# One buffer instead of two for the first expert weight in a fused attention and mixture-of-experts layer

### Which function is being tuned?

```python
W1e = w1.reshape(D, E, W).transpose(1, 0, 2)      # D = 1024, E = 8, W = 1024
W2e = w2.reshape(E, W, D)
h = jnp.einsum('td,edw->etw', xf, W1e)
a = jnp.square(jax.nn.relu(h))
y = jnp.einsum('etw,ewd->etd', a, W2e)
out = jnp.einsum('etd,te->td', y, cw)             # cw: gates, zero outside the top 2
...
x = _layernorm(x + ffn(x))
```

### Which lines change?

`w1e` has one buffer. The load of the next expert's W1 waits for the last W1 matmul of the current expert, h(e,1). W2 keeps its two buffers. The matmuls, their order and the bytes that are loaded are the same; the tile takes 16 KB less per partition, and nothing else uses them.

```diff
-    w1e = psb("w1e", [128, 2 * NCH * 1024], BF16)
+    w1e = psb("w1e", [128, NCH * 1024], BF16)
...
     def stream_w1(e):
         ldb()
-        sl = e % 2
-        if w_free[sl] is not None:
-            p.wait("gpsimd", *w_free[sl])
-        dma("gpsimd",
-            w1e[:, sl * NCH * 1024:(sl + 1) * NCH * 1024].rearrange("p (c n) -> p c n", n=1024),
+        if w_free[0] is not None:
+            p.wait("gpsimd", *w_free[0])
+        dma("gpsimd", w1e.rearrange("p (c n) -> p c n", n=1024),
             w1.rearrange("(c p) n -> p c n", p=128)[:, :, e * 1024:(e + 1) * 1024],
             s_ld, writes=[_h(w1e)])
...
-                        lhs = w1e[:, (e % 2) * NCH * 1024 + kc * 1024 + hdc * 128:
-                                  (e % 2) * NCH * 1024 + kc * 1024 + hdc * 128 + 128]
+                        lhs = w1e[:, kc * 1024 + hdc * 128: kc * 1024 + hdc * 128 + 128]
...
             if e + 1 < E:
-                h_mm_done[e] = v_h_last
-                pu = h_mm_done.get((e - 1) % E)
-                w_free[(e + 1) % 2] = (s_pe, pu) if pu is not None else None
+                w_free[0] = (s_pe, v_h_last)
                 v_w1 = stream_w1(e + 1)
         h_done[Hh] = v_h_last
-        h_mm_done[E - 1] = v_h_last
-        pu = h_mm_done.get(E - 2)
-        w_free[0] = (s_pe, pu) if pu is not None else None
+        w_free[0] = (s_pe, v_h_last)
```

### What did one profiled run look like?

How to read it: one execution, slowest core, us unless ns; L and a number is a source line. 1 busy time by engine, 2 the same in 40 slices (tenths; PEclk the granted TensorE clock), 3 DMA queues, 4 the chain that set the end, 5 groups by cost and what they waited for, 6 DMA issues and landing times.

```text
span 3330.6 us, 43501 instructions; the slowest of 8 cores (3311.8 to 3330.6 us)
## 1 busy us (share of the span) xinstructions
PE 2778.2 (83%) x13600; PEld 1288.6 (39%) x13600; DVE 1505.0 (45%) x2794; ACT 786.0 (24%) x1379; POOL 89.4 (3%) x127
## 2 busy tenths in 40 slices
PE   3578778878887499899969989987989996999992
PEld 1246345534542134344413434432434442344440
DVE  0001534353336445455555545555545555555545
ACT  1134344334533111111121111121111112111111
POOL 1000000000000000000000000000000000000000
PEclk9789788878887699999979989987999996999995
DMA  3420100110100275325334334431723533344401
GB/s 53 64 32 14 26 8 20 26 17 13 23 20 13 62 128 88 65 51 98 55 76 102 68 60 76 76 62 42 151 51 57 96 57 71 76 77 76 76 1 51
DMA packets 98764, 189.71 MB, mean 57 GB/s; under 512 B 3256, under 2 KB 11448, under 8 KB 98544
## 3 DMA queue, kind: packets, MB, share of 16 engines
q0 software_dynamic: 77744, 153.38, 27.0%
q1 hardware_dynamic: 20800, 33.56, 2.9%
HBM read 315.05 MB, written 25.17 MB: 102 GB/s over the span
## 4 chain that ended last, share of the span: by engine, by line
PE 75%; DVE 8%; DMA 5%; issue 4%; ACT 4%; DVEq 2%; ACTq 1%; POOL 0%; POOLq 0%; SPq 0%
PE ps_y L894 26%; PE ps_h L1070 26%; PE ps_mm L401 10%; PE ps_mm L551 4%; PE ps_f L225 3%; DVEq L49 2%; DMA xbt<-xs 2%; PE ps_s L445 2%; DVE y_acc L926 1%; ACT wbe L503 1%; ACT ln2scr L932 1%; DVE otok L1018 1%; ACTq L49 1%; DVE ln2t L1006 1%; DVE ln2bc L941 1%
## 5 line engine op out<-in xcount | busy, mean ns | idle before, releaser
L894 PE MATMUL ps_y<-a_sb,w2e 128*128 128x512 bf16 x4096 | 910.0, 383 | 31.2 <-DVE y_acc L903 31.2
L1070 PE MATMUL ps_h<-r1n_ps,w1e 128*128 128x512 bf16 x4096 | 916.2, 385 | 8.1 <-ACT t1u L1077 7.9
L1077 ACT ACTIVATE t1u<-ps_h 128x512 bf16<-128x512 f32 x512 | 305.6, 597 | 1384.9 <-PE ps_h L1070 1338.5
L894 PEld LDWEIGHTS ps_y<-a_sb,w2e 128*128 128x128 bf16 x4096 | 403.1, 99 | 528.4 <-issue 57.0
L1070 PEld LDWEIGHTS ps_h<-r1n_ps,w1e 128*128 128x128 bf16 x4096 | 399.8, 99 | 509.6 <-issue 54.9
L906 DVE TENSOR_TENSOR y_acc<-y_acc,ps_y 128x512 f32<-128x512 f32 x448 | 307.7, 687 | 394.7 <-PE ps_y L894 393.2
L1082 DVE TENSOR_TENSOR t1u<-t1u,ps_gb 128x512 bf16<-128x512 bf16 x256 | 176.2, 688 | 202.3 <-ACT t1u L1077 196.7
L1082 DVE TENSOR_TENSOR t1u<-t1u,ps_b 128x512 bf16<-128x512 bf16 x256 | 176.1, 688 | 178.4 <-ACT t1u L1077 176.5
L1086 DVE TENSOR_TENSOR a_sb<-t1u 128x512 bf16<-128x512 bf16 x512 | 217.7, 425 | 47.7 <-issue 0.9
L551 PE MATMUL ps_mm<-k_sb,wot_sb 128*128 128x512 bf16 x512 | 142.4, 446 | 30.5 <-DVE pscr L522 20.8
L225 PE MATMUL ps_f<-wxt_sb,wp_sb 128*128 128x512 bf16 x384 | 88.6, 395 | 83.6 <-DMA wxt_sb<-wqt 47.8
(11 more groups left out here) (153 smaller groups left out, 1668.5 us busy)
## 6 DMA issues: line engine op xcount, KB each, us to landing
w1e<-w POOLq DMA_DIRECT2D x32, 2048.0 KB, 13.2
w2e<-w POOLq DMA_DIRECT2D x32, 2048.0 KB, 15.6
out<-otok SPq DMA_DIRECT2D x8, 2048.0 KB, 7.2
xbt<-xs POOLq DMA_DIRECT2D x32, 256.0 KB, 3.9
r1n_hbm<-r1n_stg SPq DMA_DIRECT2D x8, 1024.0 KB, 5.4
r1n_ps<-r1n_hbm SPq DMA_DIRECT2D x4, 2048.0 KB, 17.4
wp_sb<-wp POOLq DMA_DIRECT2D x1, 2048.0 KB, 16.6
wxt_sb<-wqt POOLq DMA_DIRECT2D x1, 2048.0 KB, 17.4
```

What stands on the lines that cost most here:

```text
L894: En.matmul(o[:], l, r, start=a, stop=b),
L1070: En.matmul(o[:], l, r, start=a, stop=b),
L1077: va = p.do("scalar", lambda En, o=t1, i_=role.t: En.activation(o, i_[:], AF.Relu), reads=[_h(role.t)], writes=[_h(t1u)], inc=s_act)
```

### What were the times without the change?

| | before |
|---|---|
| median time, 3 runs | 3331.55 us (3329.78 to 3767.28) |
| profiled execution, its own time | 3332.14 us |
| its span on the slowest core (core 1) | 3330.6 us |
| spans of the 8 cores | 3311.8 to 3330.6 us |
| TensorE busy | 2778.2 us (83%) |
| W2 matmuls (y, line 894), 4,096 | 910.0 us busy |
| W1 matmuls (h, line 1070), 4,096 | 916.2 us busy |
| VectorE busy | 1505.0 us (45%) |
| ScalarE busy | 786.0 us (24%) |
| W1 loads, 32 | median 13.2 us to landing |
| W2 loads, 32 | median 15.6 us to landing |

### What happened to the run time?

Slower: a run takes 1.3% more time than it did.

With one buffer for W1 the kernel took 3374.02 us (median of 8 runs), 1.0127 times the time before (95% interval 1.0112 to 1.0141): 1.3% slower, which is within 2%. Ratios here, and the ranges quoted for the experiments, leave out runs in which one die was disturbed; plain medians contain them (before, for example, 3350.25 us over its 8 runs).

The account below looks back on a forecast made before the run. TensorE was taken to bound the expert stage; a 0.5 us median stall, taken as 0.9 us on average, at 25 exposed reloads adds 22 us, for 3354 us, most likely 3335 to 3405, with 0.80 for within 2%.

Parts of the forecast that it names:

- the direction, the place and the budget: Expert stage: nothing gets faster, only 31 W1 load starts move, with a budget of 13.5 us against a median landing of 13.2.
- the old lead: Expert stage before: a W1 load issued at 2111.24 us serves the block after the next W1 block, tens of microseconds later.
- 0.9 us on average: Expert boundaries: TensorE's stall per exposed W1 reload, 0.5 us at the median, more where loads collide; 25 x 0.9 is 22 us.
- the 25 boundaries: Of 31 W1 reloads, 3 hide behind the second layer norm and 3 behind the router; 25 are exposed.
- issue and wake-up: After a W1 load lands: some 0.8 us more before the waiting engine goes on, so 14.0 against 13.5 us.
- The rival of the prediction: W1 loads of all cores coincide and take 15.6 us: stall 2.9 us, 25 times 73, 3404 us; over 2% slower, chance 0.18.
- so short a gap should leave the clock alone: TensorE behind a W1 stall: clock unchanged; only longer stalls cost extra, as 276 ns a matmul behind a 5.13 us gap.

### Why was the prediction right on the verdict, and where its sum failed?

**The main cause.** The kernel is 1.3% slower because a W1 load that was issued some 67 us ahead of its use is now issued about 13.4 us ahead, the time of one W2 block; wherever the load takes longer, TensorE, which bounds the expert stage, stands still. The lead before is that of a load issued at 2111.24 us on core 1; the first block that reads it is, by the order in the code, the third W1 block behind it:

```profile
2178.10 13.99 PE L1070 MATMUL ps_h<-r1n_ps,w1e 128*128 128x512 bf16 x64
```

On the slowest core TensorE stood 35.4 us, and 8.7 us more went into matmuls at the lower clock behind the long waits, 44.1 of a difference of 43.8 us. With both buffers kept and only the late wait put in, the kernel took 3373 to 3374 us as well; with a wait one W1 block earlier it took 3330 to 3334, ratio to before 1.0000 (0.9989 to 1.0011).

**Right: the direction, the place and the budget.** The prediction said that nothing gets faster, that only the start of the W1 loads moves, and that about 13.5 us would be set against a landing of 13.2. The trace shows 13.35 us from issue to the moment when TensorE wants the weights (issue at 2631.92, first matmul at 2645.78, of which 0.51 waiting), and a median landing of 13.4. The time lay inside its range of 3335 to 3405 us, and within 2% as it held likeliest. One reading was off without harm: it took the old lead for that to the second W1 block behind the issue, and it was the third.

**Wrong in size: "0.9 us on average", 25 times, 22 us.** The prediction took one stall for each of the 25 boundaries between experts at which nothing hides the load. Measured were 35.4 us of waiting, 1.4 per boundary, and hardly any boundary was average. Nine of the 25 held 33.8 us, the other 16 together 1.6. The 0.8 us that the prediction counted for issue and wake-up was too much (0.24 us from landing to the first matmul in the chain of waits): a load that lands in about 13 us, as the undisturbed ones do, just fits in 13.35. The other part of the loss, 8.7 us of slower matmuls, stood in no term of the sum. The prediction took a margin that is nearly nil and multiplied it; what mattered was the tail of the landing times.

**Missed: the core's own slice load.** At two of the 25 boundaries the next pass's tokens are loaded at the same moment as W1 of expert 2. These two cost 17.6 us of waiting and about 5.4 of slower matmuls (16.70 and 16.64 us for blocks of 13.97), half of the loss. With the slice load put behind the W1 load the two waits fell to 4.7 us and the kernel took 3361 to 3363. The code showed it: both loads are issued at the end of expert 1. The prediction looked at one expert boundary and took it for all. The Trainium skill (DMA: Bandwidth & Descriptors, Issuing engines are not separate DMA queues) says that loads issued from different engines run on the same 16 DMA engines and interleave. This trace agrees, with 20.85 us for the W1 load beside the slice load and 12.6 for the quickest.

**Half seen: collisions between cores.** The rival of the prediction had all W1 loads take 15.6 us, "now all at the same point of every core", for 3404 us. That happened to half of the cores, for a quarter of the stage. Of each pair of neighbours (cores 0 and 1, 2 and 3, and so on) one ends 25 to 32 us behind the other. In the first pass the late core 3 had a median W1 landing of 15.2 us against 12.9 on its neighbour, core 2, and waited 16.2 us, with some 4.5 us more in two slow blocks; in the second pass, behind the slice load, its W1 loads landed in 12.6 to 13.2 us. With the W2 reloads left out, the slowest core waited 4.2 us in the first pass, and the late cores ended only 10 to 20 us behind. The gaps fit two loads end to end with W2 (W1 about 13 us and W2 13.5, 26 to 27 together, an estimate from the landings) and one without. So it seems that contention pushed the cores apart until their loads no longer met, and that the loss stopped far short of 73 us for this reason; the fall of the landings is measured, the reason is argued. The core that the page showed before had a median W1 landing of 13.2 us; five of the other seven had 15.2 to 16.7 us in the expert stage, and the trace of before shows it.

**Wrong: "so short a gap should leave the clock alone".** It holds for the short ones: blocks behind waits of 0.87 and 1.26 us took 13.97 us. But the waits were not all short. Behind 4.43 and 7.74 us the granted clock was 0.50, the lower level, at first (5 us of it behind the longer wait), and the blocks took 16.7 us. The four slow blocks of the slowest core took 9.8 us together above 13.97 each; over all W1 matmuls the difference to before is 8.7 us, a fifth of the loss. No single length divides the two cases: a block behind 2.63 us took 13.97 us, and with the slice load moved one behind 2.17 us took 15.66.

**What stays open.** That the late core is held by its neighbour's loads rather than by those of all cores rests on the spans, which differ by pairs; no run isolated it. Nor did a run isolate what holds the rest of 2 us at each of the two slice boundaries once the slice load had been moved.

### What carries over to other kernels?

When a prefetch loses lead, compare the new lead with the slow end of the landing times and not with their median, at every kind of boundary and on every core: a lead of 13.4 us against a median of 13.4 cost almost nothing at 16 boundaries and 33.8 us at nine. Look for other transfers of the same core that start at the same moment, and move those that have slack. A full second buffer isn't needed for its size but for its lead; here one more W1 block of lead (27 us in place of 13, with both buffers kept) gave everything back.

### What did the runs show of the hardware that was not expected?

A W1 load takes 12.6 us at the least, up to 18.3 with no other load of its own core under way (core 0, first pass), and 20.9 to 22.9 beside a 2 MB load of its own core (core 3). Halving its bytes took the landing to 9 to 12 us at the median only, not to half. The two cores of a pair drift apart by themselves: in the first pass and at the start of the second the late one (core 3) waits 0.9 to 4.4 us at each of seven boundaries, and behind the slice load of the second pass its loads land in 12.6 to 13.2 us. And a wait of 4.43 us in an otherwise dense stream of matmuls cost 2.8 us more behind it (a block of 16.73 in place of 13.97), since the granted clock came back at 0.50.
